# A depthwise 3x3 shared out over four engines, and a maximum moved to ScalarE in a later stage

## Chip, cores and metric

The kernel runs on one core of one Trainium2 chip. The metric is the device time of one execution in microseconds. Before the change it was 27653.55 us, the median of three runs (27585.89 to 27653.69).

## What is computed

The whole is a network of several layers on 16 images of 96 x 56 x 56. Two places matter here.

The first layer, for each image, in the words of the reference's own small functions (per channel affine maps, 1x1 convolutions and a depthwise 3x3):

```
h   = relu(bn1(conv1x1(x, w_pw1)))          # 96 -> 576 channels
h   = h * dilated_mask                      # 3x3 maximum of a spatial mask
h   = relu(bn_d(dwconv3x3(h, w_dw)))        # nine taps per channel
out = x + mask * bn2(conv1x1(h, w_pw2))     # 576 -> 96
```

Channels are gated per image: the gate is folded into the two affine maps of 576 channels.

In the selective scan layer, the step size is `dt = softplus(W_dt r + b)` and `u = dt * x`. Softplus is computed as max(v, 0) + log(1 + exp(-|v|)), with a correction for what rounding loses in 1 + e.

## The kernel before

The program is a row of phases, each with its own buffers and semaphores and a barrier behind it. In each phase, every engine has a program written out by hand; a semaphore orders the engines, and each engine takes its instructions in the order written. Every number in `wait_ge` is a count of finished steps: `after(q)` waits for step q, `room(q, n)` waits until step q - n is done, so that a ring of n buffers has room.

**The first layer** (`layer0_phase`). The 576 channels are five tiles (`HT`) of 128, 128, 128, 128 and 64 partitions. Each tile of an image has seven chunks of 8 rows (`NCH`, 448 columns), so an image has 35 chunks (`Q`). One chunk goes: PE multiplies x by the up weights (L434); ACT writes the normed relu to a ring of five (`up`, L493); POOL multiplies this by the dilated mask into the padded `grid` (L535), of which there are two, one per tile; PE adds up the first three taps in PSUM (`psD`, L451), as products with diagonal matrices; DVE adds the other six taps into the same PSUM, one `scalar_tensor_tensor` each (L646); ACT writes the normed relu to `h2` (L514). From L451 on the chunks are taken in units: a tile has three pairs (896 columns) and one single chunk, 20 units per image. `psD` holds two pairs. PE works four chunks (`BEHIND`) behind the up product with its taps. While the first tile of an image is at work, PE also makes the down product of the image before (L427: five matmuls per chunk), ACT its affine map (L484), DVE the mask and the sum with x (L630, L632). During seven units of tiles two to four PE and DVE also make the next image's mask (L421, L609), and after tile four DVE dilates it (L617 to L623) and copies the gated affine columns (L603).

**The dt phase** (`dt_phase`). There are 14 steps per image (`M`), two directions of seven chunks; in the second direction x is read transposed. A helper, `pipeline`, lays out each engine's stages with lags; in one step ACT does `log` of step m - 2, `magnitude` of m - 1, `project` of m, `exponential` and `plus_one` of m - 1. DVE does `rounding` of m - 2, `times_x` of m - 3 (two of three rows), `log1p` of m - 2, the third row of `times_x`, and `softplus` of m - 2 (L1148), which reads PE's product in `psT` and the logarithm, and writes the sum to the ring `dt`. `psT` has two halves; PE's products of step m (L1052) wait until `softplus` of m - 2 is done. SP stores dt and u for each pair of steps; `softplus` waits for the store of what lay in its slot.

Of the kernel before, what the change touches and what calls it, by code (L numbers as in the profile page):

```python
# [39 lines left out]
def after(q):  # L40

    return q + 1 + AHEAD
# [248 lines left out]
TAPS_PE = 3  # L291


def layer0_phase(nc, B, x_dram, w, x1_dram):

    with Phase(nc, "l0") as p:
        x = [p.sb(f"x{s}", [C, L]) for s in range(2)]
        pooled = p.sb("pooled", [C, B])
        wsal = p.sb("wsal", [C, HID])
        bsal = p.sb("bsal", [1, HID])  # L300
        ones = p.sb("ones", [1, B])
        score = p.sb("score", [B, HID])
        left = p.sb("left", [B, 2, HID])
        top = p.sb("top", [B, 8])
        gate = p.sb("gate", [B, HID])
# [24 lines left out]
        h2 = p.sb("h2", [128, NT, L])  # L330
        out = p.sb("out", [C, L])
# [20 lines left out]
        dw_tap = p.sem("dw_tap")  # L352
        h2_ready = p.sem("h2_ready")
# [15 lines left out]
        NC0 = 13  # L369

# [32 lines left out]
        def _(pe):  # L403
# [32 lines left out]
            def image(b, s, i, first=False, last=False):  # L436
                for u in range(Q + BEHIND):
                    if u < Q and (first or u >= BEHIND):
                        up_product(b, s, u)
                    if u >= Q and not last:  # L440
                        up_product(b + 1, 1 - s, u - Q)
                    if 0 <= u - DOWN_AT < NCH and not first:
                        down(b - 1, 1 - s, u - DOWN_AT)
                    if u >= BEHIND:
                        t, c = divmod(u - BEHIND, NCH)
                        q = b * Q + u - BEHIND
                        pe.wait_ge(grid_ready, after(q + (c < NCH - 1)))
                        pe.wait_ge(h2_ready, room(b * G + t * GT + c // 2, 2))
                        for k in range(TAPS_PE):
                            r0 = 8 * c + k // 3  # L450
                            mm = pe.matmul(psD[:, c % 4, :, 0:W], diag[:, t, k], grid[:, (t + s * NT) % 2, r0:r0 + 8, k % 3:k % 3 + W],  # L451
                                           start=k == 0, stop=k == TAPS_PE - 1)
                        mm.then_inc(dw_psum, 1)
# [13 lines left out]
        def _(act):  # L467
            for sem in (up_ready, h2_ready, o_affine):
                act.sem_inc(sem, AHEAD)
# [25 lines left out]

            def image(b, s, i, first=False, last=False):
                for u in range(Q + NORM2):
                    if u < Q and (first or u >= BEHIND):
                        up_norm(b, s, u)
                    if Q <= u < Q + BEHIND and not last:  # L500
                        up_norm(b + 1, 1 - s, u - Q)
                    if 0 <= u - DOWN_AT < NCH and not first:
                        down(b - 1, 1 - s, u - DOWN_AT)

                    if u >= NORM2:
                        t, c = divmod(u - NORM2, NCH)
                        n = HT[t][1]
                        if c % 2 == 0 and c < NCH - 1:
                            continue
                        lo, nc_ = c - c % 2, 1 + c % 2  # L510
                        act.wait_ge(dw_tap, (b * G + t * GT + c // 2 + 1) * TAPS_DVE + AHEAD)
                        if t == 0:
                            act.wait_ge(o_psum, after((b - 1) * NCH + c))
                        act.activation(h2[0:n, t, lo * CH:(c + 1) * CH].rearrange("p (r w) -> p r w", w=W),  # L514
                                       psD[0:n, lo % 4:lo % 4 + nc_, :, 0:W].rearrange("p s r w -> p (s r) w"), ACT.Relu,
                                       scale=cur[s][0:n, 2, t:t + 1], bias=cur[s][0:n, 3, t:t + 1]).then_inc(h2_ready, 1)
# [4 lines left out]
        @block.gpsimd  # L521
        def _(pool):
            pool.sem_inc(grid_ready, AHEAD)
            pool.wait_ge(dv, ALL_DONE)

            def image(b, s, i):
                pool.wait_ge(dil_ready, after(4 * b + 3))
                for t in range(NT):
                    n = HT[t][1]

                    pool.wait_ge(dw_tap, (b * G + t * GT - GT) * TAPS_DVE + AHEAD)
                    for c in range(NCH):
                        u = t * NCH + c
                        pool.wait_ge(up_ready, after(b * Q + u))
                        pool.tensor_tensor(grid[0:n, (t + s * NT) % 2, 1 + 8 * c:9 + 8 * c, 1:W + 1], up[0:n, u % UP],  # L535
                                           dil[0:n, s, 8 * c:8 * c + 8], ALU.mult).then_inc(grid_ready, 1)
            with pool.Fori(0, B // 2) as i:
                for s in range(2):
                    image(2 * i + s, s, i)

        @block.vector
        def _(v):
# [91 lines left out]
            def image(b, s, i, first=False, last=False):  # L634
                for t in range(NT):
                    for lo in range(0, NCH, 2):
# [5 lines left out]
                        for n, k in enumerate(range(TAPS_PE, 9)):  # L642
                            if n:
                                v.wait_ge(dw_tap, after(q * TAPS_DVE + n - 1))
# [253 lines left out]
def dt_phase(nc, B, xc_dram, w, dt_dram, u_dram, b_dram, bc_dram, a_dram):  # L898
# [7 lines left out]
    with Phase(nc, "dt") as p:  # L906
# [23 lines left out]
        abs_ready = p.sem("abs_ready")  # L930
        exp_ready = p.sem("exp_ready")
# [99 lines left out]
        def _(pe):  # L1031
# [14 lines left out]
            def dt_proj(b, s, i, m):  # L1046
# [3 lines left out]
                pe.wait_ge(dt_ready, room(q, 2))  # L1050
# [6 lines left out]
        def _(act):  # L1057
            for sem in (raw_ready, abs_ready, exp_ready, w1_ready, ln_ready, hi_ready, mid_ready):
                act.sem_inc(sem, AHEAD)
# [14 lines left out]
            def magnitude(b, s, i, m):  # L1074
# [3 lines left out]
                act.activation(e[:, m % 2], psT[:, m % 2, :, 0:CH], ACT.Abs).then_inc(abs_ready, 1)  # L1078

# [40 lines left out]
            pipeline(act, B, [(2, log), (1, magnitude), (0, project), (1, exponential), (16, load_packed), (18, high), (20, middle), (1, plus_one)], M)  # L1120

        @block.vector
        def _(v):
# [17 lines left out]
            def softplus(b, s, i, m):  # L1141
# [3 lines left out]
                v.wait_ge(u_ready, room(q, 2 * DR - 1))  # L1145
                if m % NCH % 2 == 0:
                    v.wait_ge(dt_stored[r], 48 * stores_before(b, m, DR) + 48)
                v.scalar_tensor_tensor(dt[:, r, :, half], psT[:, m % 2, :, 0:CH], 0.0, ln[:, m % 2], ALU.max, ALU.add).then_inc(dt_ready, 1)  # L1148
# [1442 lines left out]
```

## Time and profile before

| | |
|---|---|
| median of three runs | 27653.55 us |
| the profiled execution | 27626.79 us, span 27624.8 us |
| PE busy | 21176.3 us (77%) |
| DVE busy | 22340.2 us (81%) |
| ACT busy | 12696.9 us (46%) |
| POOL busy | 15255.8 us (55%) |
| mean granted TensorE clock | 0.931 of 2.4 GHz |
| first layer's taps | first and last at 208.2 and 3091.4 us |
| dt phase | first and last product of PE at 4784.5 and 6748.6 us |

Times are of one profiled execution, counted from its span's start. Busy is the time in which an engine executes; "idle before" is what it stood still before an instruction, and the name behind the arrow is what released it. The stretch from 6820 to 21770 us is the scan, which the change leaves alone; its rows are of use for durations. In the rows, `l_` and `dt_` are the names of the two phases.

### The profile page before, as it was taken

To read this page: it belongs to the slowest core of one execution; us is meant where nothing else is said; L and a number is where in the kernel's file an instruction comes from. 1 tells how busy PE (TensorE), PEld (TensorE's weight loads), DVE (VectorE), ACT (ScalarE), POOL (GpSimd) and SP (SyncE) were. 2 spreads that over 40 slices of the span, in tenths; PEclk is the share of its full clock that TensorE was granted. 3 is DMA by queue.
4 is the path that set the end of the run, shared out by engine and by line. 5 is a ranking of instruction groups with operands and counts; after the bars stand their busy time and mean duration, and the time that the engine had idled before them with its cause. 6 is when DMAs were issued, how large, how long until landed. Compare 5 with 4: busy or idle time off the path is not lost. (4 is left out here: it accounts for less than half of the span.)

```text
span 27624.8 us, 288146 instructions
## 1 busy us (share of the span) xinstructions
PE 21176.3 (77%) x72027; PEld 10648.8 (39%) x72027; DVE 22340.2 (81%) x22077; ACT 12696.9 (46%) x16279; POOL 15255.8 (55%) x8804
## 2 busy tenths in 40 slices
PE   6888899666777777777777777777777458978888
PEld 2333344222333333333333333333333123575585
DVE  7777620777999999999999999999999753466676
ACT  1222331665444444444444444444444235546556
POOL 1222100001999999999999999999999421002003
PEclk9999999877999999999999999999999779988988
DMA  1000353777888888888888888888888993345435
GB/s 40 15 11 15 74 126 99 210 212 211 198 199 199 195 198 197 199 196 198 197 196 200 196 199 196 199 199 197 199 197 199 205 237 98 97 94 88 110 78 88
DMA packets 2232983, 4321.95 MB, mean 156 GB/s; under 512 B 883639, under 2 KB 1156823, under 8 KB 2185850
## 3 DMA queue, kind: packets, MB, share of 16 engines
q1 hardware_dynamic: 2195546, 4162.02, 66.9%
q10 hardware_dynamic: 36096, 147.74, 1.6%
q14 instruction: 1193, 9.77, 0.1%
q8 instruction: 148, 2.42, 0.0%
HBM read 3507.55 MB, written 801.75 MB: 156 GB/s over the span
## 5 line engine op out<-in xcount | busy, mean ns | idle before, releaser
L1508 POOL TENSOR_TENSOR scan_c_then_hc<-scan_h,scan_c_then_hc 128x784 f32<-128x784 f32 x6144 | 11218.3, 1850 | 626.4 <-DVE scan_h L1477 622.3
L1365 PE MATMUL scan_psY<-scan_c_then_hc,scan_ident 128*128 128x512 f32 (+1 forms) x24576 | 9006.4, 499 | 11.0 <-ACT scan_y L1422 9.7
L1477 DVE TENSOR_TENSOR_SCAN scan_h<-scan_da,scan_h,scan_psB 128x784 f32<-128x784 f32 x3456 | 6232.1, 1830 | 0.0
L1412 ACT ACTIVATE scan_da<-scan_dt,scan_at 128x784 f32<-128x784 f32 x4608 | 4345.5, 943 | 3851.4 <-DVE scan_h L1477 3851.4
L1365 PEld LDWEIGHTS scan_psY<-scan_c_then_hc,scan_ident 128*128 128x128 f32 x24576 | 4404.5, 193 | 3725.8 <-issue 3048.5
L1352 PE MATMUL scan_psB<-scan_brow,scan_sel 96*128 96x512 bf16 (+1 forms) x12288 | 2900.3, 338 | 3779.9 <-DVE scan_h L1477 3566.1
L1500 POOL TENSOR_TENSOR scan_b_then_db<-scan_u,scan_b_then_db 128x784 f32<-128x784 f32 x1536 | 2847.5, 1854 | 4139.6 <-ACT scan_b_then_db L1400 4139.2
L1458 DVE TENSOR_TENSOR scan_psB<-scan_u,scan_psB 128x784 f32<-128x784 f32 x4608 | 4287.4, 959 | 309.6 <-PE scan_psB L1352 258.8
L1352 PEld LDWEIGHTS scan_psB<-scan_brow,scan_sel 96*128 96x128 bf16 x12288 | 845.6, 98 | 5806.9 <-DVE scan_h L1477 5319.6
L1400 ACT ACTIVATE scan_b_then_db<-scan_psB 128x784 f32<-128x784 f32 x1536 | 1266.1, 824 | 2731.4 <-PE scan_psB L1352 2446.5
L646 DVE SCALAR_TENSOR_TENSOR l_psD<-l_grid,l_wdw,l_psD 128x896 f32<-128x896 f32 (+1 forms) x1920 | 1984.9, 1039 | 587.6 <-PE l_psD L451 530.6
L2363 POOL TENSOR_TENSOR output_tiny<-output_bq 128x1 f32<-128x1 f32 x224 | 95.4, 426 | 4209.4 <-DVE output_h L2415 4209.4
L1477 DVE TENSOR_TENSOR_SCAN scan_h<-scan_psB,scan_h,scan_b_then_db 128x784 f32<-128x784 f32 x1152 | 2098.2, 1821 | 0.0
L1477 DVE TENSOR_TENSOR_SCAN scan_h<-scan_da,scan_psB 128x784 f32<-128x784 f32 x1152 | 2008.1, 1770 | 0.0
L535 POOL TENSOR_TENSOR l_grid<-l_up,l_dil 128x448 f32<-128x448 f32 (+1 forms) x560 | 627.1, 1126 | 2449.6 <-ACT l_up L493 2243.2
L1412 ACT ACTIVATE scan_psB<-scan_dt,scan_at 128x784 f32<-128x784 f32 x1536 | 1409.2, 917 | 1076.0 <-DVE scan_h L1477 1076.0
L451 PE MATMUL l_psD<-l_grid,l_diag 128*128 128x448 f32 x3360 | 1513.9, 589 | 229.5 <-ACT l_h L514 224.6
L1052 PE MATMUL dt_psT<-dt_raw,dt_wdt 128*128 128x448 f32 x1344 | 790.5, 741 | 630.1 <-DVE dt_dt L1148 629.7
L451 PEld LDWEIGHTS l_psD<-l_grid,l_diag 128*128 128x128 f32 x3360 | 659.4, 204 | 1042.7 <-issue 769.9
L873 PE MATMUL conv_ps<-conv_x,conv_band 112*112 112x424 f32 (+3 forms) x2688 | 982.6, 528 | 31.7 <-DMA conv_band<-dw_pad 31.7
L514 ACT ACTIVATE l_h<-l_psD,l_cur 128x896 f32<-128x896 f32 (+1 forms) x320 | 321.0, 1003 | 1286.3 <-DVE l_psD L646 1285.1
L855 DVE MEMSET conv_pad<- 1x1 f32 x96 | 5.7, 59 | 944.7 <-ACT conv_o L888 943.7
(246 smaller groups left out, 25682.2 us busy)
## 6 DMA issues: line engine op xcount, KB each, us to landing
scan_c_then_hc<-bc_rows SPq DMA_DIRECT2D x3072, 784.0 KB, 9.0
scan_dt<-dt SPq DMA_DIRECT2D x384, 392.0 KB
scan_u<-u SPq DMA_DIRECT2D x384, 392.0 KB
dt<-dt_dt SPq DMA_DIRECT2D x96, 896.0 KB, 3.9
u<-dt_u SPq DMA_DIRECT2D x96, 896.0 KB, 5.8
spectrum_y<-first_step SPq DMA_DIRECT2D x64, 1218.0 KB
y<-scan_y ACTq DMA_DIRECT2D x192, 392.0 KB, 8.6
scan_brow<-b_rows SPq DMA_DIRECT2D x384, 147.0 KB
```

What stands on the lines that cost most here:

```text
L451: mm = pe.matmul(psD[:, c % 4, :, 0:W], diag[:, t, k], grid[:, (t + s * NT) % 2, r0:r0 + 8, k % 3:k % 3 + W], start=k == 0, stop=k == TAPS ...
L646: v.scalar_tensor_tensor(a, grid[:, (t + s * NT) % 2, r0:r0 + 8 * nc_, k % 3:k % 3 + W], wdw[:, t, k:k + 1], a, ALU.mult, ALU.add).then_in ...
L873: mm = pe.matmul(out[:, :, lo:lo + n_], band[s][:, k], x[s][:, bs, lo + d:lo + d + n_], start=j == 0, stop=j == KSZ - 1)
L1052: mm = pe.matmul(psT[:, m % 2, t, 0:CH], wdt[:, m // NCH, t], raw[:, r, half], start=True, stop=True)
L1352: mm = pe.matmul(psB[:, out, lo:hi], sel[d][:, n, :], brow[d][:, t0 + lo:t0 + hi], start=True, stop=True)
L1365: mm = pe.matmul(psY[:, lo:hi], ident[:], hc[:, i % CR, lo:hi], start=n == 0 and d == 0, stop=n == NS - 1)
L1400: act.activation(bsb[:], psB[:, slot(d * G + g, SECOND), 0:SC], ACT.Copy).then_inc(bsb_ready, 1)
L1412: act.activation(out, dt[d][:, t0:t0 + SC], ACT.Exp, bias=0.0, scale=at[d][:, n:n + 1]).then_inc(da_ready, 1)
L1458: dve.tensor_tensor(db, u[d][:, t0:t0 + SC], db, ALU.mult).then_inc(db_ready, 1)
L1477: dve.tensor_tensor_scan(h[:, n, way], decay[:, way], db[:, way], 0.0 if c == 0 else h[:, n, last:last + 1], ALU.mult, ALU.add).then_inc(h ...
L1500: pool.tensor_tensor(bsb[:], u[d][:, t0:t0 + SC], bsb[:], ALU.mult).then_inc(dbsb_ready, 1)
L1508: pool.tensor_tensor(c, h[:, n], c, ALU.mult).then_inc(hc_ready, 1)
```

## The change

In the first layer PE makes two taps, DVE the next four. ACT makes the last three: it writes grid times the tap's column to `tap_sum` (two buffers) and to `taps` (two buffers, one for each of the other two taps). POOL adds these two to `tap_sum`, and DVE adds `tap_sum` to PSUM in a fifth operation. PE now makes the taps of both chunks of a unit together, at the unit's second chunk. POOL's masks are issued four chunks ahead of its adds. ACT issues the copies of the unit that ends at the next chunk, and the norm of the unit that ended two chunks ago. Some small buffers of the gate computation are laid into `h2`.

In the dt phase ACT gets a stage `positive`, behind `magnitude`: it writes max(x, 0) from `psT` to the dt ring. It carries the two ring waits that `softplus` had. PE's products wait for `positive` instead of `softplus`, and `softplus` adds the logarithm to the dt ring in place.

The core of the diff:

```diff
-TAPS_PE = 3
+TAPS_PE = 2
+TAPS_ACT = 3
@@ buffers
+        tap_sum = p.sb("tap_sum", [128, 2, 16, W])
+        taps = p.sb("taps", [128, TAPS_ACT - 1, 16, W])
@@
-        TAPS_DVE = 9 - TAPS_PE
+        TAPS_DVE = 9 - TAPS_PE - TAPS_ACT
+        STEPS = TAPS_DVE + 1
         BEHIND = 4
-        NORM2 = BEHIND + 1
+        NORM2 = 2
@@ PE
+                        if c % 2 or c == NCH - 1:
+                            pe.wait_ge(grid_ready, after(b * Q + u - BEHIND + (c < NCH - 1)))
+                            pe.wait_ge(h2_ready, room(b * G + t * GT + c // 2, 2))
+                            for cc in range(c - c % 2, c + 1):
+                                for k in range(TAPS_PE):
...
@@ ACT
+            def scaled_taps(b, s, unit):
+                t, lo, nc_, g = unit
+                q = b * G + g
+                act.wait_ge(grid_ready, after(b * Q + t * NCH + min(lo + nc_, NCH - 1)))
+                for n in range(TAPS_ACT):
+                    k = 9 - TAPS_ACT + n
+                    if n == 0:
+                        act.wait_ge(dw_tap, (q - 1) * STEPS + AHEAD)
+                    else:
+                        act.wait_ge(tap_added, (q - 1) * (TAPS_ACT - 1) + n + AHEAD)
+                    r0 = 8 * lo + k // 3
+                    dst = taps[:, n - 1, 0:8 * nc_] if n else tap_sum[:, g % 2, 0:8 * nc_]
+                    act.activation(dst, grid[:, (t + s * NT) % 2, r0:r0 + 8 * nc_, k % 3:k % 3 + W], ACT.Copy,
+                                   scale=wdw[:, t, k:k + 1]).then_inc(tap_ready, 1)
...
+                for u in range(Q + NORM2 * last):
+                    if u + BEHIND < Q:
+                        up_norm(b, s, u + BEHIND)
+                    elif not last:
+                        up_norm(b + 1, 1 - s, u + BEHIND - Q)
+                    if u + 1 < Q and unit_ending(u + 1):
+                        scaled_taps(b, s, unit_ending(u + 1))
+                    if u < NCH and not first:
+                        down(b - 1, 1 - s, u)
+                    if u >= NORM2 and unit_ending(u - NORM2):
+                        norm2(b, s, unit_ending(u - NORM2))
...
@@ POOL
+            def add_taps(b, unit):
+                t, lo, nc_, g = unit
+                q = b * G + g
+                for n in range(1, TAPS_ACT):
+                    pool.wait_ge(tap_ready, q * TAPS_ACT + n + 1 + AHEAD)
+                    if n > 1:
+                        pool.wait_ge(tap_added, q * (TAPS_ACT - 1) + n - 1 + AHEAD)
+                    acc = tap_sum[:, g % 2, 0:8 * nc_]
+                    pool.tensor_tensor(acc, acc, taps[:, n - 1, 0:8 * nc_], ALU.add).then_inc(tap_added, 1)
...
+                for u in range(Q):
+                    if u + BEHIND < Q:
+                        masked(b, s, u + BEHIND)
+                    elif not last:
+                        masked(b + 1, 1 - s, u + BEHIND - Q)
+                    if unit_ending(u):
+                        add_taps(b, unit_ending(u))
@@ DVE
+                        v.wait_ge(tap_added, (q + 1) * (TAPS_ACT - 1) + AHEAD)
+                        v.wait_ge(dw_tap, after(q * STEPS + TAPS_DVE - 1))
+                        v.tensor_tensor(a, tap_sum[:, (t * GT + lo // 2) % 2, 0:8 * nc_], a, ALU.add).then_inc(dw_tap, 1)
@@ dt phase, PE
-                pe.wait_ge(dt_ready, room(q, 2))
+                pe.wait_ge(pos_ready, room(q, 2))
@@ dt phase, ACT
+            def positive(b, s, i, m):
+                q = b * M + m
+                r, half = place(m, DR)
+                act.wait_ge(u_ready, room(q, 2 * DR - 1))
+                if m % NCH % 2 == 0:
+                    act.wait_ge(dt_stored[r], 48 * stores_before(b, m, DR) + 48)
+                act.activation(dt[:, r, :, half], psT[:, m % 2, :, 0:CH], ACT.Relu).then_inc(pos_ready, 1)
...
-            pipeline(act, B, [(2, log), (1, magnitude), (0, project), (1, exponential), (16, load_packed), (18, high), (20, middle), (1, plus_one)], M)
+            pipeline(act, B, [(2, log), (1, magnitude), (1, positive), (0, project), (1, exponential), (16, load_packed), (18, high), (20, middle), (1, plus_one)], M)
@@ dt phase, DVE
-                v.scalar_tensor_tensor(dt[:, r, :, half], psT[:, m % 2, :, 0:CH], 0.0, ln[:, m % 2], ALU.max, ALU.add).then_inc(dt_ready, 1)
+                v.wait_ge(pos_ready, after(q))
+                v.tensor_tensor(dt[:, r, :, half], dt[:, r, :, half], ln[:, m % 2], ALU.add).then_inc(dt_ready, 1)
```

## Rows read from the trace of the kernel before

**Rows 1.** Busy time by stretch: us, then each engine, clock, DMA share, GB/s.
```profile
1000.00:1183.00 183.00, 158.01 (x365) 68.02 (x363) 144.53 (x148) 48.39 (x62) 39.55 (x35) 0.91 0.05 14
...
4780.00:6770.00 1990.00, 1334.92 (x2240) 524.68 (x2240) 1542.17 (x1376) 1324.37 (x1152) 0.00 (x0) 0.80 0.73 208
```

**Rows 2.** Waits, 400 to 2900 us: who for whom, us, times, longest.
```profile
POOL l_grid L535 <- ACT l_up L493: 1961.1, 413, 12.6
...
DVE l_psD L646 <- PE l_psD L451: 453.6, 102, 11.4
```

**Rows 3.** DVE in order of time, first layer: start, us, line, [idle before].
```profile
1099.98 2.87 DVE L646 SCALAR_TENSOR_TENSOR l_psD<-l_grid,l_wdw,l_psD 128x448 f32<-128x448 f32 x4
1114.15 7.11 DVE L646 SCALAR_TENSOR_TENSOR l_psD<-l_grid,l_wdw,l_psD 128x896 f32<-128x896 f32 x6 [11.30 <-PE l_psD L451]
...
1157.49 14.12 DVE L646 SCALAR_TENSOR_TENSOR l_psD<-l_grid,l_wdw,l_psD 128x896 f32<-128x896 f32 x12
...
1189.79 14.13 DVE L646 SCALAR_TENSOR_TENSOR l_psD<-l_grid,l_wdw,l_psD 128x896 f32<-128x896 f32 x12 [5.41 <-PE l_psD L451]
...
1275.74 11.33 DVE L646 SCALAR_TENSOR_TENSOR l_psD<-l_grid,l_wdw,l_psD 128x896 f32<-128x896 f32 x12 [2.01 <-PE l_psD L451]
```

**Rows 4.** PE in order of time, first layer.
```profile
1165.78 3.99 PE L451 MATMUL l_psD<-l_grid,l_diag 128*128 128x448 f32 x6 [2.29 <-ACT l_h L514]
...
1181.34 4.85 PE L451 MATMUL l_psD<-l_grid,l_diag 128*128 128x448 f32 x6 [4.57 <-ACT l_h L514]
...
1187.33 2.42 PE L451 MATMUL l_psD<-l_grid,l_diag 128*128 128x448 f32 x6
```

**Rows 5.** Waits of the dt phase, 4850 to 6650 us.
```profile
PE dt_psT L1052 <- DVE dt_dt L1148: 583.6, 161, 13.8
...
DVE dt_u L1163 <- DMA u<-dt_u: 134.0, 49, 9.3
```

**Rows 6.** Groups by shape, first layer: count, busy us, mean ns, idle before.
```profile
L646 DVE SCALAR_TENSOR_TENSOR l_psD<-l_grid,l_wdw,l_psD 128x896 f32<-128x896 f32 x1440 | 1657.7, 1155 | 573.5 <-PE l_psD L451 530.6
...
L646 DVE SCALAR_TENSOR_TENSOR l_psD<-l_grid,l_wdw,l_psD 128x448 f32<-128x448 f32 x480 | 330.5, 688 | 14.1
L493 ACT ACTIVATE l_up<-l_psU,l_cur 128x448 f32<-128x448 f32 x448 | 314.6, 720 | 466.9 <-PE l_psU L434 447.8 <-issue 12.9 <-POOL l_grid L535 6.2
```

**Rows 7.** The scan: two rows of the page, one of the line L1458.
```profile
L1508 POOL TENSOR_TENSOR scan_c_then_hc<-scan_h,scan_c_then_hc 128x784 f32<-128x784 f32 x6144 | 11218.3, 1850 | 626.4 <-DVE scan_h L1477 622.3
...
L1412 ACT ACTIVATE scan_da<-scan_dt,scan_at 128x784 f32<-128x784 f32 x4608 | 4345.5, 943 | 3851.4 <-DVE scan_h L1477 3851.4
...
L1458 DVE TENSOR_TENSOR scan_psB<-scan_u,scan_psB x4608: 950/956/980, 6819.7 to 21769.8; 128x784 f32<-128x784 f32 x192
```

**Rows 8.** ACT in order of time, dt phase.
```profile
5531.71 1.41 ACT L1089 ACTIVATE dt_w<-dt_e_then_lost,dt_one 128x1344 f32<-128x1344 f32 x1 [3.77 <-issue]
...
5581.05 1.29 ACT L1078 ACTIVATE dt_e_then_lost<-dt_psT 128x1344 f32<-128x1344 f32 x1 [7.66 <-PE dt_psT L1052]
...
5586.79 1.27 ACT L1078 ACTIVATE dt_e_then_lost<-dt_psT 128x1344 f32<-128x1344 f32 x1
```

**Rows 9.** Around a dilation: DVE, then POOL, in order of time.
```profile
1250.33 2.18 DVE L617 TENSOR_TENSOR l_wide<-l_mask 128x3248 bf16<-128x3248 bf16 x1 [0.24 <-DVE l_mask L609]
...
1254.43 1.79 DVE L621 TENSOR_TENSOR l_dil<-l_wide 128x3136 bf16<-128x3136 bf16 x1
...
1259.61 14.12 DVE L646 SCALAR_TENSOR_TENSOR l_psD<-l_grid,l_wdw,l_psD 128x896 f32<-128x896 f32 x12
...
1249.72 1.03 POOL L535 TENSOR_TENSOR l_grid<-l_up,l_dil 64x448 f32<-64x448 f32 x1 [8.50 <-ACT l_up L493]
1254.65 2.47 POOL L535 TENSOR_TENSOR l_grid<-l_up,l_dil 64x448 f32<-64x448 f32 x1 [3.90 <-ACT l_up L493]
```

**Rows 10.** DVE in order of time, dt phase, second half of an image.
```profile
5604.95 1.54 DVE L1148 SCALAR_TENSOR_TENSOR dt_dt<-dt_psT,dt_ln 128x1344 f32<-128x1344 f32 x1
...
5612.08 1.54 DVE L1148 SCALAR_TENSOR_TENSOR dt_dt<-dt_psT,dt_ln 128x1344 f32<-128x1344 f32 x1
```

More of the change, by code:

```diff
@@ L330, in layer0_phase @@
         h2 = p.sb("h2", [128, NT, L])
+        score = h2[0:B, 0, 0:HID]
+        left = h2[0:B, 0, HID:3 * HID].rearrange("p (r h) -> p r h", r=2)
+        gate = h2[0:B, 0, 3 * HID:4 * HID]
+        wsal = h2[0:C, 1, 0:HID]
+        bsal = h2[0:1, 1, HID:2 * HID]
+        tap_sum = p.sb("tap_sum", [128, 2, 16, W])
+        taps = p.sb("taps", [128, TAPS_ACT - 1, 16, W])
         out = p.sb("out", [C, L])
@@ L445, in image @@
                         t, c = divmod(u - BEHIND, NCH)
[L446 to L453, printed above, removed]
+                        if c % 2 or c == NCH - 1:
[3 more added lines that the diff above has]
+                                for k in range(TAPS_PE):
+                                    r0 = 8 * cc + k // 3
+                                    mm = pe.matmul(psD[:, cc % 4, :, 0:W], diag[:, t, k], grid[:, (t + s * NT) % 2, r0:r0 + 8, k % 3:k % 3 + W],
+                                                   start=k == 0, stop=k == TAPS_PE - 1)
+                                mm.then_inc(dw_psum, 1)
                         k = t * GT + c // 2 - MASK_AT
@@ L467, in _ @@
         def _(act):
-            for sem in (up_ready, h2_ready, o_affine):
+            for sem in (up_ready, h2_ready, o_affine, tap_ready):
                 act.sem_inc(sem, AHEAD)
@@ new lines, in norm2 @@
+            def norm2(b, s, unit):
+                t, lo, nc_, g = unit
+                n = HT[t][1]
+                act.wait_ge(dw_tap, (b * G + g + 1) * STEPS + AHEAD)
+                if t == 0:
+                    act.wait_ge(o_psum, after((b - 1) * NCH + lo + nc_ - 1))
+                act.activation(h2[0:n, t, lo * CH:(lo + nc_) * CH].rearrange("p (r w) -> p r w", w=W),
+                               psD[0:n, lo % 4:lo % 4 + nc_, :, 0:W].rearrange("p s r w -> p (s r) w"), ACT.Relu,
+                               scale=cur[s][0:n, 2, t:t + 1], bias=cur[s][0:n, 3, t:t + 1]).then_inc(h2_ready, 1)
@@ L496, in image @@
             def image(b, s, i, first=False, last=False):
-                for u in range(Q + NORM2):
-                    if u < Q and (first or u >= BEHIND):
+                if first:
+                    for u in range(BEHIND):
                         up_norm(b, s, u)
[L500 to L516, printed above, removed]
@@ new lines, in image @@
+                for u in range(Q + NORM2 * last):
[9 more added lines that the diff above has]
+                        norm2(b, s, unit_ending(u - NORM2))
+                    if u < NORM2 and not first and unit_ending(u - NORM2 + Q):
+                        norm2(b - 1, 1 - s, unit_ending(u - NORM2 + Q))
@@ L522, in _ @@
         def _(pool):
-            pool.sem_inc(grid_ready, AHEAD)
+            for sem in (grid_ready, tap_added):
+                pool.sem_inc(sem, AHEAD)
             pool.wait_ge(dv, ALL_DONE)
[L526 to L536, printed above, removed]
@@ L537, in _, with masked @@
-            with pool.Fori(0, B // 2) as i:
-                for s in range(2):
-                    image(2 * i + s, s, i)
+            def masked(b, s, u):
+                t, c = divmod(u, NCH)
+                n = HT[t][1]
+                if u == 0:
+                    pool.wait_ge(dil_ready, after(4 * b + 3))
+                if c == 0:
+                    pool.wait_ge(dw_tap, (b * G + t * GT - GT) * STEPS + AHEAD)
+                pool.wait_ge(up_ready, after(b * Q + u))
+                pool.tensor_tensor(grid[0:n, (t + s * NT) % 2, 1 + 8 * c:9 + 8 * c, 1:W + 1], up[0:n, u % UP],
+                                   dil[0:n, s, 8 * c:8 * c + 8], ALU.mult).then_inc(grid_ready, 1)
@@ new lines, in image @@
+            def image(b, s, i, first=False, last=False):
+                if first:
+                    for u in range(BEHIND):
+                        masked(b, s, u)
+                for u in range(Q):
[5 more added lines that the diff above has]
+                        add_taps(b, unit_ending(u))
+            images_of_three(pool, B, image)
```

23 lines of the change are left out of this document (12 added, 11 removed).

## The prediction

> **What bounds the kernel now.** I read the table by stretches first, then in the two stages that the diff touches the waits, then the engines' order of time. Each tap loop of the first layer runs at 0.91 of TensorE's clock with PE busy 158 and DVE busy 145 of 183 us per image, ACT 48 and POOL 40 [rows 1]. Neither is full; the view of waits says that DVE loses 454 of 2500 us to PE's taps, and POOL waits 1961 us for ACT [rows 2]. In order of time one image goes from the end of one last tap group (1099.98 + 2.87 = 1102.85) to the next (1275.74 + 11.33 = 1287.07): 184.2 us. Up to 1157.49 the first of five channel tiles runs beside the 1x1 down product of the previous image: 54.6 us, with DVE gaps as the 11.30 in the row. There PE is the bound. The other four tiles take 129.6 us; DVE's own work there is 12 pair units of 7.1, four single units of 4.3 and about 13 us of mask, dilation and gate copies, some 115 us, and the remaining 14 are gaps such as the 5.41 [rows 3]. These come where PE had to wait for ACT's h2: after 2.29 and 4.57 us of idling its six passes took 3.99 and 4.85 us where they take 2.42 otherwise, so it stood at the lower level, 1.2 GHz, at least for a part [rows 4].
>
> The dt stage (224 steps in about 1980 us, 8.84 us each), has PE at clock 0.80, DVE busy 1542, ACT 1324, DMA at 0.73 of 1990 us [rows 1]. PE waits 584 us there for DVE's last operation of a step, which frees the PSUM half, and DVE waits 134 us for stores of u [rows 5]. So a loop over two steps binds it: DVE's softplus end, PE's three products, ACT's magnitude, exponential and plus one, then DVE again.
>
> **First layer, what goes and comes.** Per image PE loses 35 matmuls. Three matmuls are six passes in 2.42 us [rows 4]; one pass alone shows as 0.54, so there is a pass every (2.42 - 0.54) / 5 = 0.375 us, and a matmul is 0.75: minus 26 us. DVE loses two multiply-adds of each unit and gets one add of SBUF to PSUM: 5 operations for 6. The rows have such an add at 0.96 us for 784 columns [rows 7] and the multiply-add at 1.155 for 896 [rows 6]; I take 1.12 and a step of 1.185 for a tap (7.11 / 6): 5.9 us per pair unit for 7.1, 3.6 for 4.3, minus some 21 us per image. ACT gets three scaled copies of a unit. No row has them; the nearest is a scaled activation of 784 columns, 943 ns [rows 7], the bounds are 0.72 (448 columns [rows 6]) and 1.29 us (1344 columns [rows 8]); 1.04 for 896 is nearest, 0.63 for a single. ACT goes from 48 to about 101 us of 184. POOL gets two adds: 1850 ns for 784 columns [rows 7], so 2.11 for 896, and 1.04 for 448 as its mask product has (1.03 [rows 9]). Bounds: 2.05 (twice that product) and, if something holds POOL up as in [rows 9], 2.47/1.03 times as long, 5.1. POOL goes from 40 to about 113 us.
>
> **The new order.** The copies have one buffer each, so ACT's third copy of unit j+1 waits for POOL's second add of unit j. Behind it in ACT's queue stands the up norm, POOL's next mask product waits for that norm, and POOL's two adds stand behind this product. That closes a ring per pair unit: 1.04 (copy) + 0.72 (norm) + 1.04 (mask) + 2 x 2.11 (adds) + 0.1 of hand-over = 7.1 us; for a single unit 0.63 + 0.72 + 1.04 + 2.08 = 4.5. DVE needs only 5.9 (6.5 with a mask chunk), so it is the ring that sets the pace, and DVE's last add waits about 1 us in each unit. PE needs 2 up products and 4 taps, 4.5 us, after ACT's h2, and even a burst at 1.2 GHz (6 us) ends about when DVE comes to it. The four tiles: 12 x 7.1 + 4 x 4.5 = 103 us. The dilation takes DVE away for 9.3 us (1250.33 to 1259.61 [rows 9]); after it DVE, at 3 x 5.9 + 3.6, is behind the ring's 25.8 us by 4.8. Then 2 us for PE at its lower clock. Beside the dilation POOL now has 2.11 us adds queued.
>
> On that point the rows show: POOL's product of 1.03 us took 2.47 us when it began at 1254.65, inside the dilation's 1254.43 to 1256.22 [rows 9]. From this row, four operations of DVE that each wait for an add cost 0 to 8.5 us; I take 4. Sum 103 + 4.8 + 2 + 4 = 114 for 129.6: minus 15.6.
>
> The Trainium skill, SBUF — State Buffer, section "SBUF: two separate sides", says that a DVE operation with two SBUF inputs and a GpSimd operation that reads SBUF take one port pair in turns, each for its whole length. By that rule, the row agrees, and the taps (one SBUF tensor and PSUM) would stay free of it; were the scalar column a second input, the first rival below would be the case.
>
> In the first tile PE stays the bound (7 chunks of up, five down, taps): 7 x 0.75 = 5.3 us less. ACT's copies lie inside the 3.75 us of down passes, and POOL's adds end before DVE's taps do. Together 20.8 per image; the first image has no down part, the last no dilation, so times 15.5 = 322. Less 1.5 us per image for hand-overs that the old order didn't have: 300 us. Bounds 100 (PE's gaps stay as they are and only half of DVE's saving shows) and 400 (no clash at the dilation). The smaller diag setup and the scratch laid into h2 are one-time work before image 0, at nothing: 5 small DVE operations less.
>
> **dt stage.** DVE's last operation keeps its length: both forms stream 1344 columns, 1.55 us [rows 10]. ACT gets a second read of the same PSUM tile: like the magnitude's 1.29, of which 1.19 is spacing. An ACT step is 5586.79 - 5581.05 = 5.74 now [rows 8], 6.93 then. PE's products wait for this instead of DVE: the PSUM half is free some 7 us earlier, and the 584 us of waiting go. Moved with it are the waits for the dt store's landing and for u, which now stand in ACT's queue ahead of the projection; the slot is reused eight steps later, so they should be met. What is late next: in the half with untransposed x ACT (6.93; DVE, at 1542 / 224 = 6.9 on average and 7.13 in the other half, takes at most 6.7), in the other DVE, 5612.08 - 5604.95 = 7.13 [rows 10]. Seven steps of each, and on ACT the packed load (3.77 us gap [rows 8]) and two casts of 1568 columns, put at 1.3 each after the 1.29 of 1344: 48.5 + 49.9 + 6.4 = 105 us per image for 124, 305 us in all. But the same bytes must move: 0.73 of 1990 us is 91 us per image at full DMA use, so a step of 7.5 us needs 0.87. DVE's 134 us of waiting for u's stores stay and I let them grow: 9 us per image off, 160 us left. Bounds: 20 (DMA gives no more than it does now, every gap comes back as a wait for stores) and 300.
>
> The Trainium skill, ScalarE: Activation LUTs, section "Rules for kernel authors", says to put relu on VectorE and not on ScalarE. By it the added activation is pure cost: 224 x 1.19 = 267 us if ACT were the path. Here it isn't before the loop is opened, so I take the 160.
>
> **Sum.** 27626.8 is the profiled execution's own time (span 27624.8); 27627 - 300 - 160 = 27167. The median shown is 26.8 higher, so 27194, rounded 27190.
>
> **Rivals.**
> A, the port (slower): DVE's five operations per unit and POOL's four take turns. Then a pair unit is 5.9 + 6.3 = 12.2 us, a single 6.7, the four tiles 182 us for 129.6: plus 52 x 16 = 840, with dt's 160 off it 28330. It decides from the point where the collisions cost over 31 us per image (21 + 10 of gains), about 1 us in each of the 32 adds of four tiles. Against it: the 896 column tap has mean 1155 ns beside POOL's products [rows 6], and the scan's PSUM add holds 950 to 980 beside a POOL that is never empty [rows 7]. For it: [rows 9]. Chance 0.07.
> B, dt is held by DMA: waits for u's stores take what the PSUM wait gives, 20 to 60 us remain, and the first layer gives 250: 27350. For it: share 0.73 already, 134 us of waits. Against: the share can rise by a quarter. Chance 0.20.
> C, both parts give their whole sums, 400 + 300: 26950. Chance 0.08.
> D, the ring is so stretched by in-order waits (9 us a unit) that the first layer gives nothing, and dt little: 27600. Chance 0.06.
> Forecast: 0.59, own range 27050 to 27320.
>
> **Numbers.** About 0.3% (83 us) is what a measurement can tell from none. Faster: 0.59 + 0.20 + 0.08 + 0.01 of D's tail = 0.88; same 0.05; slower 0.07. The range leaves out A, D and a part of C: 26960 to 27480.
>
> **What would show it.** In the changed profile the first layer's image should be about 163 us, the POOL add 2.1 us, ACT's third copy waiting for POOL, DVE's new add waiting for POOL and no longer its taps for PE; the taps at 1155 ns (longer: A). In dt the wait of PE for the dt line should be gone, the phase 1820 us, DMA share 0.8, and DVE's waits for u's store above 142 us. If the first layer ends later than 2900 us or dt takes over 1950, the forecast is wrong.

## The result: slower by half a per cent, from three parts of different sign

The changed kernel takes 27762.0 us (median of five, 27737.66 to 27794.06) for 27653.55: a ratio of 1.0051, 95% interval 1.0034 to 1.0068. The forecast was 27190, with a range of 26960 to 27480. The first and last starts of the lines at the borders of the stages show where the time went, in the two profiled executions (spans 27624.8 and 27735.9 us):

| stretch | before | after | difference |
|---|---|---|---|
| start to last output sum of the first layer | 3134.2 | 3221.0 | +86.8 |
| from there to dt's first product | 1650.3 | 1647.9 | -2.4 |
| dt stage, to its last product u | 1978.2 | 1850.1 | -128.1 |
| scan, first to last product with B | 14950.1 | 15106.5 | +156.4 |
| rest | 5912.0 | 5910.4 | -1.6 |

So the first layer lost where 300 were to be gained, dt gained near what was forecast, and the scan, of which no line was edited, lost most of all. The first layer's miss, 387 us, is enough by itself to put the total out of the range (27190 + 387 = 27577); the scan's 156 alone would not have been.

**First layer.** By stretch (columns as in [rows 1]), the kernel after:

```profile
400.00:2900.00 2500.00, 1843.05 (x3929) 768.38 (x3927) 1765.90 (x1696) 1308.71 (x1625) 1536.04 (x1000) 0.84 0.05 14
```

POOL is up from 542 to 1536 us and ACT from 662 to 1309, as they were meant to be. DVE has less to do, 1766 us busy for 1994, and TensorE's mean granted clock fell from 0.91 to 0.84. Who waits for whom, over the layer (for [rows 2]; the first line stands against 530.6 us before over the same stage):

```profile
DVE l_psD L701 <- PE l_psD L465: 802.8, 174, 10.6
PEld l_psD L465 <- ACT l_h L531: 739.4, 154, 8.6
PE l_psD L465 <- ACT l_h L531: 722.4, 179, 8.0
...
ACT l_taps L522 <- POOL l_tap_sum L581: 357.3, 193, 3.5
```

DVE's taps wait more for PE than before though PE has a third fewer of them; PE waits for ACT's h2, and ACT for POOL. DVE in order of time shows where, at each tile's single chunk and the pair after it (for [rows 3]):

```profile
1197.64 4.72 DVE L701 SCALAR_TENSOR_TENSOR l_psD<-l_grid,l_wdw,l_psD 128x896 f32<-128x896 f32 x4
1203.44 1.09 DVE L705 TENSOR_TENSOR l_psD<-l_tap_sum,l_psD 128x896 f32<-128x896 f32 x1 [1.08 <-POOL l_tap_sum L581]
1208.45 2.86 DVE L701 SCALAR_TENSOR_TENSOR l_psD<-l_grid,l_wdw,l_psD 128x448 f32<-128x448 f32 x4 [3.92 <-PE l_psD L465]
...
1220.36 4.73 DVE L701 SCALAR_TENSOR_TENSOR l_psD<-l_grid,l_wdw,l_psD 128x896 f32<-128x896 f32 x4 [8.38 <-PE l_psD L465]
...
1242.70 2.86 DVE L701 SCALAR_TENSOR_TENSOR l_psD<-l_grid,l_wdw,l_psD 128x448 f32<-128x448 f32 x4 [3.33 <-PE l_psD L465]
...
1254.90 4.73 DVE L701 SCALAR_TENSOR_TENSOR l_psD<-l_grid,l_wdw,l_psD 128x896 f32<-128x896 f32 x4 [8.08 <-PE l_psD L465]
```

There are gaps of 3.92 and 8.38, then of 3.33 and 8.08 us; between pairs there are almost none. In this image the short gap comes before the single chunk of four of the five tiles (3.3 to 3.9 us). The long one comes at these two borders between tiles; after the next tile it is 0.17 us, behind the dilation, and the 10.5 us at the image's own border had their like before (11.30). ACT's order at the first of these borders shows the reason:

```profile
1197.92 0.66 ACT L522 ACTIVATE l_tap_sum<-l_grid,l_wdw 128x448 f32<-128x448 f32 x1
1201.19 0.67 ACT L522 ACTIVATE l_taps<-l_grid,l_wdw 128x448 f32<-128x448 f32 x1 [2.62 <-POOL l_tap_sum L581]
1203.35 0.67 ACT L522 ACTIVATE l_taps<-l_grid,l_wdw 128x448 f32<-128x448 f32 x1 [1.49 <-POOL l_tap_sum L581]
1203.92 1.08 ACT L531 ACTIVATE l_h<-l_psD,l_cur 128x896 f32<-128x896 f32 x1
...
1210.45 1.03 ACT L522 ACTIVATE l_tap_sum<-l_grid,l_wdw 128x896 f32<-128x896 f32 x1
1211.38 1.96 ACT L522 ACTIVATE l_taps<-l_grid,l_wdw 128x896 f32<-128x896 f32 x2
1213.24 1.08 ACT L531 ACTIVATE l_h<-l_psD,l_cur 128x896 f32<-128x896 f32 x1
```

The norm of the second pair (L531 at 1203.92) stands behind the three copies of the single chunk, which wait 2.62 and 1.49 us for POOL; DVE had come to that pair's last add at 1196.63. The norm of the third pair (1213.24) stands behind the copies of the next tile (1210.45 on), and these behind an up norm that waited 4.20 us for PE. PE cannot make the single chunk's taps before the first of these norms, nor the next pair's before the second (for [rows 4]):

```profile
1205.06 3.35 PE L465 MATMUL l_psD<-l_grid,l_diag 128*128 128x448 f32 x4 [7.88 <-ACT l_h L531]
...
1214.38 5.94 PE L465 MATMUL l_psD<-l_grid,l_diag 128*128 128x448 f32 x8 [3.84 <-ACT l_h L531]
...
1221.66 3.17 PE L465 MATMUL l_psD<-l_grid,l_diag 128*128 128x448 f32 x8
```

It waits 7.88 and 3.84 us, and then takes 5.94 us for eight passes that take 3.17 in the row after: after the idling the granted clock is 0.54 from 1214.4 to 1220.3 us, the lower of its levels (1.2 GHz) for nearly all of it, and 1.00 in the row after. In the mean an image takes 187.7 us (L678 starts at 539.8 and, 13 images later, at 2980.3) for 182.5 before (L623, 526.0 to 2898.3); the forecast was about 163. The 184.2 us of the prediction are one image, somewhat longer than the mean.

**dt stage.** Waits of the stage (for [rows 5]):

```profile
PE dt_psT L1111 <- ACT dt_raw L1131: 525.7, 194, 7.7
...
DVE dt_u L1228 <- DMA u<-dt_u: 224.8, 51, 8.3
ACT dt_e_then_lost L1137 <- DVE dt_ln L1206: 150.1, 47, 6.8
DVE dt_e_then_lost L1200 <- ACT dt_w L1156: 114.2, 44, 34.4
```

PE now waits for ACT's projection, which is next in its own chain, and no longer for DVE. DVE's waits for stores of u are up from 142 us over the whole stage to 225, DMA's share from 0.73 to 0.78, ACT busy from 1322 to 1587 of 1852 us.

**Scan.** Its loop takes 47 turns (16 images by three tiles of channels, less the first). At one turn, first before, then after (PE, ACT and DVE in order of time):

```profile
7435.23 3.57 DVE L1477 TENSOR_TENSOR_SCAN scan_h<-scan_da,scan_h,scan_psB 128x784 f32<-128x784 f32 x2
...
7437.13 0.51 PE L1352 MATMUL scan_psB<-scan_brow,scan_sel 96*128 96x512 bf16 x2 [0.79 <-DVE scan_h L1477]
7439.88 0.82 ACT L1400 ACTIVATE scan_b_then_db<-scan_psB 128x784 f32<-128x784 f32 x1 [6.19 <-issue]
7439.98 0.98 DVE L1458 TENSOR_TENSOR scan_psB<-scan_u,scan_psB 128x784 f32<-128x784 f32 x1 [1.17 <-issue]
```

```profile
7389.11 3.58 DVE L1542 TENSOR_TENSOR_SCAN scan_h<-scan_da,scan_h,scan_psB 128x784 f32<-128x784 f32 x2
...
7394.39 0.83 PE L1417 MATMUL scan_psB<-scan_brow,scan_sel 96*128 96x512 bf16 x2 [5.93 <-issue]
...
7398.30 1.86 DVE L1523 TENSOR_TENSOR scan_psB<-scan_u,scan_psB 128x784 f32<-128x784 f32 x2 [5.62 <-PE scan_psB L1417]
```

Before, ACT stood 6.19 us waiting for nothing the profile knows ("issue"), and DVE lost 1.17. After, PE stood 5.93 us and DVE 5.62. The lines of the queues that carry instructions, in the scan alone, before and after:

```profile
q14 instruction: 967, 7.92, 0.2%
q8 instruction: 13, 0.21, 0.0%
```

```profile
q8 instruction: 427, 7.00, 0.2%
q14 instruction: 736, 6.03, 0.2%
```

q8 carries 427 packets for 13, about nine in each of the 47 turns (7.00 MB in 427: 16.4 KB each). q14 carries 736 for 967, 231 fewer, about five in each turn (6.03 MB in 736: 8.2 KB each). The experiments below show that the first goes with PE's stall and the second with ACT's.

### The profile page after: what moved, and what is told of

Same layout as the page of the kernel before. It is cut to its first block and busy times, and to the rows that moved or that the text cites. A ratio compares the mean times of both kernels' runs of the same rounds, so it can differ in the third digit from the quotient of the medians.

```text
span 27735.9 us, 288799 instructions
## 1 busy us (share of the span) xinstructions
PE 20810.0 (75%) x70907; PEld 10450.9 (38%) x70907; DVE 22116.7 (80%) x21752; ACT 13769.0 (50%) x17463; POOL 16475.2 (59%) x9444
## 5 line engine op out<-in xcount | busy, mean ns | idle before, releaser
L1565 POOL TENSOR_TENSOR scan_b_then_db<-scan_u,scan_b_then_db 128x784 f32<-128x784 f32 x1536 | 2845.3, 1852 | 4067.2 <-ACT scan_b_then_db L1465 4067.2
L701 DVE SCALAR_TENSOR_TENSOR l_psD<-l_grid,l_wdw,l_psD 128x896 f32<-128x896 f32 (+1 forms) x1280 | 1329.0, 1038 | 837.0 <-PE l_psD L465 802.8
L465 PE MATMUL l_psD<-l_grid,l_diag 128*128 128x448 f32 x2240 | 1184.3, 680 | 727.3 <-ACT l_h L531 722.4
L581 POOL TENSOR_TENSOR l_tap_sum<-l_tap_sum,l_taps 128x896 f32<-128x896 f32 (+1 forms) x640 | 1219.0, 1905 | 30.0 <-ACT l_taps L522 2.0
L465 PEld LDWEIGHTS l_psD<-l_grid,l_diag 128*128 128x128 f32 x2240 | 500.0, 235 | 1362.1 <-ACT l_h L531 739.4
L507 ACT ACTIVATE l_up<-l_psU,l_cur 128x448 f32<-128x448 f32 (+1 forms) x560 | 401.4, 717 | 860.9 <-PE l_psU L447 835.5
```

Source lines behind the costliest of these rows:

```text
L465: mm = pe.matmul(psD[:, cc % 4, :, 0:W], diag[:, t, k], grid[:, (t + s * NT) % 2, r0:r0 + 8, k % 3:k % 3 + W], start=k == 0, stop=k == TAP ...
L581: pool.tensor_tensor(acc, acc, taps[:, n - 1, 0:8 * nc_], ALU.add).then_inc(tap_added, 1)
L1565: pool.tensor_tensor(bsb[:], u[d][:, t0:t0 + SC], bsb[:], ALU.mult).then_inc(dbsb_ready, 1)
```

## The experiments

Times are medians, ratios against runs of the kernel before on the same chip. The stages of all (profiled executions):

| kernel | median | ratio (95%) | first layer ends | dt | scan |
|---|---|---|---|---|---|
| e1 dt alone | 27451.95 | 0.9946 (0.9926 to 0.9966) | 3120.6 | 1848.7 | 14904.5 |
| e2 first layer alone | 27876.12 | 1.0093 (1.0076 to 1.0109) | 3219.1 | 1967.9 | 15104.8 |
| e3 norm first | 27388.51 | 0.9915 (0.9898 to 0.9932) | 2881.5 | 1845.3 | 15105.0 |
| e4 623 on PE | 27545.14 | 0.9972 (0.9962 to 0.9983) | 3219.4 | 1846.1 | 14904.5 |
| e5 before, 145 on PE | 27780.14 | 1.0062 (1.0041 to 1.0084) | 3109.5 | 1972.5 | 15111.7 |
| e6 111 on PE | 27549.77 | 0.9975 (0.9963 to 0.9987) | 3219.6 | 1848.4 | 14902.7 |
| e7 short adds | 27358.43 | 0.9904 (0.9870 to 0.9937) | 2849.6 | 1851.8 | 15103.4 |
| e8 e3 and 623 on PE | 27244.13 | 0.9864 (0.9837 to 0.9891) | 2878.1 | 1849.3 | 14964.5 |
| e9 dt alone, late release | 27655.51 | 1.0011 (1.0001 to 1.0020) | 3123.4 | 2050.0 | 14903.2 |
| e10 e8 and 238 on ACT | 27175.56 | 0.9845 (0.9828 to 0.9861) | 2881.6 | 1845.9 | 14905.3 |
| e11 e3 and short adds | 27154.98 | 0.9836 (0.9814 to 0.9858) | 2625.9 | 1845.9 | 15110.6 |

### e1 and e2: each part alone

e1 is the kernel before with only the dt hunks of the diff, e2 with only those of the first layer.

> The kernel before with the dt stage of the change alone. The changed kernel's dt stage ran 1850.6 us for 1978.6, so both theories expect minus 128 us there. They differ in the scan, which ran 15106 us for 14950 though nothing in it was edited. Theory P (place of code): the scan is slower because PE's program ahead of it got shorter and PE's stall at the loop's turn moved; here PE's program is as long as before, so the scan takes 14950 and the whole gains about 130 us. Theory D (the dt stage leaves something behind, as data in HBM or queues): the scan takes about 15106 here too, and the whole gains nothing.

> The kernel before with the first layer's change alone. Both theories: first layer ends 87 us later than before. Theory P: PE's program ahead of the scan is as short as in the changed kernel, the scan takes about 15106 us, the whole is some 240 us slower. Theory D: scan 14950, the whole 87 us slower.

The scan goes with the first layer's part, not with dt's: 14904.5 us in e1, 15104.8 in e2. Theory D is out. e1 gained a little more than expected, as its scan is also 46 us faster than before's. There ACT's stall is gone (189 us of "issue" before its copy of B in the kernel before, none in e1), and q14 carries 736 packets in the scan for 967; e1 edits ACT's program too. So the scan of the changed kernel has lost one stall and gained another: 15106.5 is 202 us above 14904.5 by PE's, and 14950.1 was 46 us above it by ACT's.

### e4, e5, e6: empty instructions on PE

```diff
+            for _ in range(623):
+                pe.sem_inc(filler, 1)
             for sem in (mask_logit, up_psum, dw_psum, o_psum):
                 pe.sem_inc(sem, AHEAD)
```

e5 is the kernel before with 145, e6 the changed kernel with 111. The number 623 is how much shorter PE's program ahead of the scan has become: it has 140 fewer matmuls written out (35 in each of four image bodies), each of two weight loads and two passes, and 63 fewer other instructions: 560 + 63.

> The changed kernel with 623 empty semaphore increments at the head of PE's program, while PE waits for the loads; they restore about the length that PE's program ahead of the scan had before the change. Theory P: PE's stall of about 5.9 us at each turn of the scan's loop goes, the scan takes 14950 us or less, the whole gains 150 us or more over the changed kernel. Theory D, or a cause that is not PE's place of code: scan stays at 15106, nothing gained.

> The kernel before, nothing edited but 145 empty semaphore increments at the head of PE's program. 623 instructions fewer slowed the scan; the instruction queues move packets of 16.4 KB, estimated 256 instructions each, and -623 is 145 to the next multiple of 256. If the place within such a packet decides (theory M), this kernel has the changed kernel's slow scan: 15105 us for 14950, PE stalls of about 6 us at each turn, the whole some 150 us slower. If the absolute place or the program's length decides (theory A), it stays at about 14950 and 27613.

> The changed kernel with 111 increments (623 less 2 x 256) in place of 623. Theory M: the scan takes 14905 us as with 623, the whole about 27545. Theory A: 15106 and 27762.

Theory M held on both sides. The changed kernel with 623 or 111 increments has a scan of 14904.5 and 14902.7 us and q8 carries 13 packets again; the kernel before, its work untouched, becomes 0.6% slower with 145 of them, 15111.7 us in the scan. What PE sat idle for before the products with the selection (us and times) was 102.6 us of "issue" before the change and 686.9 after; in e4 and in e5 it is:

```profile
  issue: 101.0, 102
```

```profile
  issue: 693.4, 261
```

That the place counts modulo 256 instructions rests on four places of PE's program (0 and -512 good, +145 and -623 bad). They would fit a period of 512, or a divisor of 256, as well, and how wide the good and the bad zones are was not tried.

### e3: the norm ahead of the copies

```diff
@@ ACT, image
+                    if u >= NORM2 and unit_ending(u - NORM2):
+                        norm2(b, s, unit_ending(u - NORM2))
+                    if u < NORM2 and not first and unit_ending(u - NORM2 + Q):
+                        norm2(b - 1, 1 - s, unit_ending(u - NORM2 + Q))
                     if u + 1 < Q and unit_ending(u + 1):
                         scaled_taps(b, s, unit_ending(u + 1))
                     if u < NCH and not first:
                         down(b - 1, 1 - s, u)
-                    if u >= NORM2 and unit_ending(u - NORM2):
-                        norm2(b, s, unit_ending(u - NORM2))
-                    if u < NORM2 and not first and unit_ending(u - NORM2 + Q):
-                        norm2(b - 1, 1 - s, unit_ending(u - NORM2 + Q))
```

> The changed kernel, but ACT issues the norm of a finished unit before the scaled copies of the next one, not behind them. Theory N (norm behind copies): the gaps of DVE at each tile's single chunk (3 to 4 us) and at the next tile's first pair (4 to 10 us) come from PE waiting for h2, whose norm stands behind copies that wait for POOL; here PE's 1460 us of waiting for ACT's norm fall by half or more, and the first layer ends at about 2900 us instead of 3221. Rival C (clock): the gaps come from TensorE's lower clock (0.84) after idling; then the order changes little, under 60 us. The scan, if PE's place of code decides, stays at 15106.

The layer ends at 2881.5 us, 339.5 earlier: theory N. The mean clock hardly changed (0.86 from 1000 to 2500 us, for 0.84 in the changed kernel), so it went along with the gaps and did not cause most of them. Waits and DVE's order in e3:

```profile
DVE l_psD L701 <- PE l_psD L465: 391.0, 108, 12.2
ACT l_taps L522 <- POOL l_tap_sum L581: 365.2, 274, 2.5
...
PEld l_psD L465 <- ACT l_h L531: 223.8, 118, 5.7
```

```profile
1210.01 2.38 DVE L687 TENSOR_TENSOR l_out<-l_out,l_x 96x448 f32<-96x448 f32 x1
1214.42 4.73 DVE L701 SCALAR_TENSOR_TENSOR l_psD<-l_grid,l_wdw,l_psD 128x896 f32<-128x896 f32 x4 [2.03 <-PE l_psD L465]
...
1246.80 4.72 DVE L701 SCALAR_TENSOR_TENSOR l_psD<-l_grid,l_wdw,l_psD 128x896 f32<-128x896 f32 x4
1252.81 1.10 DVE L705 TENSOR_TENSOR l_psD<-l_tap_sum,l_psD 128x896 f32<-128x896 f32 x1 [1.29 <-POOL l_tap_sum L581]
1253.82 4.73 DVE L701 SCALAR_TENSOR_TENSOR l_psD<-l_grid,l_wdw,l_psD 128x896 f32<-128x896 f32 x4
...
1260.81 2.86 DVE L701 SCALAR_TENSOR_TENSOR l_psD<-l_grid,l_wdw,l_psD 128x448 f32<-128x448 f32 x4
1264.55 0.63 DVE L705 TENSOR_TENSOR l_psD<-l_tap_sum,l_psD 128x448 f32<-128x448 f32 x1 [0.88 <-POOL l_tap_sum L581]
1269.02 4.73 DVE L701 SCALAR_TENSOR_TENSOR l_psD<-l_grid,l_wdw,l_psD 128x896 f32<-128x896 f32 x4 [3.84 <-PE l_psD L465]
```

Now the pace within a tile is one unit each 7.0 us (1246.80, 1253.82, 1260.81), and DVE's new add waits about 1.3 us for POOL: the ring of the prediction, at its 7.1. Of the gaps at this tile's end the first is gone (the single chunk's add waits 0.88 us for POOL instead), and 3.84 us are left of the second. The mean image takes 167.3 us (L678, 494.2 to 2668.9).

### e7 and e11: POOL's adds cut short

```diff
-                    acc = tap_sum[:, g % 2, 0:8 * nc_]
-                    pool.tensor_tensor(acc, acc, taps[:, n - 1, 0:8 * nc_], ALU.add).then_inc(tap_added, 1)
+                    acc = tap_sum[:, g % 2, 0:1]
+                    pool.tensor_tensor(acc, acc, taps[:, n - 1, 0:1], ALU.add).then_inc(tap_added, 1)
```

Fifteen of sixteen rows of each add are left out, so these two kernels do not compute the layer's result; they serve for the time alone.

> The changed kernel, POOL's two adds cut to the first row of 56 columns of the unit's 16; so 15/16 of the added work is left out. Theory N (norm behind copies that wait for POOL): copies no longer wait, ACT reaches the norm at once, and most of the gaps before DVE's taps at tile ends go: the first layer ends before 2850 us. Port: DVE's last output sum goes back from 2.38 to 0.62 us and the dilation's third operation from 4.54 to about 2. If instead TensorE's clock makes the gaps, they stay and the first layer ends after 3150.

> Norm ahead of the copies and POOL's adds cut to one row, so 15/16 of the adds' work is left out. It tells what POOL's adds still cost once the order is right. If the ring copy-norm-mask-adds of 7.1 us per pair sets the pace in e3, DVE's own 5.9 to 6.5 us per unit does here, and the first layer ends about 250 us earlier than e3's 2882 (16 images of 12 pairs by 0.9 us and some 4 us of port collisions). If PE at its lower clock sets it, it ends within 80 us of 2882.

Without the copies' waits the layer ends at 2849.6 us in the old order, just at the bound given. But DVE still waits 596 us for PE, of 803, so most of this waiting stayed, where it was expected to go. DVE in e7, at a border of tiles and at a single chunk:

```profile
1129.26 4.73 DVE L701 SCALAR_TENSOR_TENSOR l_psD<-l_grid,l_wdw,l_psD 128x896 f32<-128x896 f32 x4 [8.09 <-PE l_psD L465]
...
1148.91 2.87 DVE L701 SCALAR_TENSOR_TENSOR l_psD<-l_grid,l_wdw,l_psD 128x448 f32<-128x448 f32 x4 [0.49 <-PE l_psD L465]
```

The gap at the single chunk goes with the copies' waits for POOL; the long gap at the next tile stays. That one hangs on the order itself, and e3 about halves it. With the order mended too the layer ends at 2625.9, 256 us before e3: there the adds set the pace, as expected. Of these 256 us 59 are the dilation's four operations, which take 139 us over the layer for 198 in e3.

The same lines of DVE in the changed kernel, with POOL beside the output sum, and in e7, an output sum and the dilation's third step:

```profile
1098.43 4.53 DVE L676 TENSOR_TENSOR l_dil<-l_wide 128x3136 bf16<-128x3136 bf16 x1
...
1150.77 4.88 POOL L581 TENSOR_TENSOR l_tap_sum<-l_tap_sum,l_taps 128x896 f32<-128x896 f32 x2
1151.32 2.38 DVE L687 TENSOR_TENSOR l_out<-l_out,l_x 96x448 f32<-96x448 f32 x1
```

```profile
1157.10 2.50 DVE L676 TENSOR_TENSOR l_dil<-l_wide 128x3136 bf16<-128x3136 bf16 x1
...
1201.00 0.62 DVE L687 TENSOR_TENSOR l_out<-l_out,l_x 96x448 f32<-96x448 f32 x1
```

2.38 against 0.62 us, 4.53 against 2.50: operations of DVE with two SBUF inputs stood while a POOL add of 2.1 us ran. Over the layer such operations (L676, L678, L685, L687) are busy 348 us in the changed kernel and 232.5 in e7. That is what the Trainium skill, SBUF — State Buffer, section "SBUF: two separate sides", says of the port pair; the multiply-adds of grid to PSUM kept their 1155 ns in the changed kernel, so by that rule, the trace agrees, they are free of it.

Busy time is not yet loss. In e3 the output sum takes 2.38 us and DVE then waits 2.03 for PE (rows above); in e11 the same sum takes 0.62 and the wait is 3.79:

```profile
1110.03 0.62 DVE L687 TENSOR_TENSOR l_out<-l_out,l_x 96x448 f32<-96x448 f32 x1
1114.44 4.73 DVE L701 SCALAR_TENSOR_TENSOR l_psD<-l_grid,l_wdw,l_psD 128x896 f32<-128x896 f32 x4 [3.79 <-PE l_psD L465]
```

In both, the next taps come 12.86 us after those before them (1201.56 to 1214.42, 1101.58 to 1114.44). At these places of the first tile PE is late anyway, and the stretched sum costs nothing.

### e9: PE's release in the dt stage undone

```diff
-                pe.wait_ge(pos_ready, room(q, 2))
+                pe.wait_ge(dt_ready, room(q, 2))
```

> The dt stage's change alone as in e1, but PE's products wait for softplus again and not for positive. Theory L (the loop over two steps): the gain of 129 us comes from the earlier release; without it ACT's added 1.19 us of spacing stands inside the loop and the stage takes 1978 us or more, up to 1978 + 112 x 1.19 = 2110. Rival R: the gain comes from elsewhere, as the waits for u and the dt store that left DVE's queue; then the stage stays near 1850.

2050.0 us for 1848.7: theory L, near the middle of its span. The moved maximum costs 72 us against the kernel before by itself and the release that it makes possible is worth 201. Its waits:

```profile
PE dt_psT L1053 <- DVE dt_dt L1155: 653.0, 148, 7.9
DVE dt_e_then_lost L1142 <- ACT dt_w L1098: 433.3, 149, 35.2
```

### e8 and e10: both causes mended

e8 is e3 with 623 increments on PE; e10 has 238 increments at the head of ACT's program as well.

> Norm ahead of the copies, and 623 increments at the head of PE's program. If the two causes are independent the gains add: 27388 less 200 us, about 27190, with the first layer ending at 2882 and the scan at 14905. If the scan's stall depends on more than PE's place (ACT's program is 18 instructions longer), up to 27390.

> e8 with 238 increments at the head of ACT's program as well: its 18 instructions more than the changed kernel and 238 make 256. If ACT's stall of 184 us in the scan also hangs on the place modulo 256, it goes, the scan takes 14905 us for 14965 and the whole some 27185. If not, nothing changes: 27244.

In e8 PE's stall went, but ACT's came (184 us of "issue" before its copy of B, as 189 in the kernel before), and the scan took 14964.5 us. The order of e3 has made ACT's program 18 instructions longer; with 238 more, which makes 256, the stall went in e10 too. The instruction queues tell the same in every kernel:

| packets in the scan, q8 and q14 | kernels | scan |
|---|---|---|
| 13 and 967 | before, e8 | 14950.1, 14964.5 |
| 13 (e9: 12) and 736 | e1, e4, e6, e9, e10 | 14902.7 to 14905.3 |
| 427 and 736 | changed, e7 | 15106.5, 15103.4 |
| 427 and 967 | e2, e3, e5, e11 | 15104.8 to 15111.7 |

So q8's extra packets go with PE's stall and some 200 us, q14's with ACT's and 46 to 59 us; where PE stalls, ACT's adds 8 us at most. q14's packets are half as long as q8's, and a period half as long would fit e10 as well. So the first two causes are independent, and the third is of the second's kind. e10 is the fastest full version, 27175.56 us, 1.55% under the kernel before.

## Why the prediction was wrong, by its own steps

**What bounds the kernel.** The two places were read rightly: PE in the first tile, gaps of PE elsewhere, the loop over two steps in dt. e9 shows the last by itself.

**Prices.** ACT's copy is 1.032 us (taken: 1.04), POOL's add 2.163 with its collisions (2.11), DVE's add 1.096 (1.12), the tap 1.155 as before, the maximum 1.284 (1.29). None of them made the error.

**The new order, the step that failed.** "That closes a ring per pair unit ... it is the ring that sets the pace", and 12 x 7.1 + 4 x 4.5 for the four tiles. The ring is real, 7.0 us in e3. But it was worked out for a row of pairs, in which ACT's norm comes in a step without copies, and then used for the single chunks too. At a tile's end the list of ACT puts copies of one unit ahead of the norm of another, twice: the single chunk's copies ahead of the second pair's norm, and the next tile's first copies ahead of the third pair's. The wait that the change adds was priced for what is behind it in the pair case alone; behind it at the tile's end stood the norm that PE needs. The price is 339.5 us by e3, of the 387 between minus 300 forecast and plus 87 measured. What the prediction gave as its own sign, DVE's new add waiting for POOL and no longer its taps for PE, is what e3 shows within a tile; in the changed kernel the taps wait 803 us for PE and the add 37 for POOL.

**Collisions.** 4 us per image were taken for the dilation. Its four operations are busy 132.5 us over the layer before, 185.3 in the changed kernel and 197.7 in e3: for the 15 dilations that run beside the tile loops, 3.5 and 4.3 us each. That term had the right size. The output sums have two SBUF inputs as well and were not in the list; they take 84 us more than before over the layer (222.9 for 138.5), but where the rows above show it, this is time in which DVE would have waited for PE. What makes up the 47 us between the forecast's end of the layer (3134 - 300 = 2834) and e3's 2881.5 was not split up.

**dt.** Forecast 160, measured 128, bounds 20 to 300. The sum was right in kind: DVE's waits for u's stores grew from 142 to 225 us, which is 5 us per image of the 9 taken off; ACT's waits of 150 us for DVE's log1p were not in the sum.

**What was costed at nothing.** The scan: 156 us. It is PE's new stall, 202 us, less ACT's old one, 46. The prediction had no term for what a program of another length does to a loop that stands behind it, and so the sum of three stages became a sum of two. No rival had it either. Without this the whole would have been some 45 us faster than before in the two profiled executions (111.1 - 156.4 = -45.3), which is within 0.3%.

**Rivals.** A (the port holds DVE's taps) was the only one on the slower side and is not what happened: the taps never stretched. D had the right kind, "in-order waits", and the layer gaining nothing, at a chance of 0.06. By the stage alone that was the case that came, though not as 9 us for every unit: the pairs kept their pace and the tiles' ends lost.

What stays open: why the place of the loop makes q8 carry nine packets a turn or none, and with what period, was not settled, and the remaining gaps of 4 to 11.5 us at the borders of tiles and images in e3 were not split up.

## What to carry to other kernels

When a change puts a wait into an engine's list, write out the whole period of that list, with its short last unit, and look for each instruction behind the wait at each place: the steady case gives the pace, the odd one the loss. Compare the stages that were not edited first; here one of them holds more than either edited stage, and two kernels whose programs differ in length before a long loop can differ by 1.3% of that loop for no other reason, so put every edited engine's program back to its old place before judging an edit by the total.

## What the hardware showed that was not expected

A loop's turn can stall an engine for about 6 us with nothing that the profile names (5.93 for PE, 6.19 for ACT in the rows above): 202 us of a scan of 15106.5 in 47 turns for PE (e4 against the changed kernel), 59 for ACT (e10 against e8). That its instructions are then brought again is a reading of the packets, and no row shows it as such. 145 instructions that do nothing and run while the engine is idle made an otherwise equal kernel 0.6% slower (e5), 111 made another 0.8% faster than it was (e6 against the changed kernel). The instruction queues' packet counts in a stretch tell the cases apart, 427 against 13 and 967 against 736.
